# Last loop and MLP of a two-layer decoder: where turned tokens, a root table and rounding stand

## The edit

The first four pairs of turned tokens move from steps 18 and 19 of the loop to step 20, behind the last weighing and the projection of tiles 12 and 13. Weight pieces 14, 15 and 16 move one place later (step 19 has none). An activation that brings in the table of roots moves from step 23 to step 21. The rounding of the tokens' third and fourth quarters, which stood inside the MLP's loop on ScalarE and VectorE, is done by VectorE alone ahead of the loop; the integers of these quarters are then made in MLP steps 3 and 9 rather than 9 and 15. The first maximum uses PSUM bank 4 rather than 7.

```diff
-        FT.update({22: [15, 16], 23: [17]})
+        FT.update({19: [], 22: [14, 15], 23: [16, 17]})
...
-        XT = {18: [0, 1], 19: [2, 3], 22: [4, 5], 23: [6, 7]}
+        XT = {20: [0, 1, 2, 3], 22: [4, 5], 23: [6, 7]}
...
+                if x == 21:
+                    e.activation(f_sq[:, :], f_cl[:, :], ACT.Sqrt)
                 if x == N_C - 1:
-                    e.activation(f_sq[:, :], f_cl[:, :], ACT.Sqrt)
                     root(e, 0, 12, 16)
                     e.activation(f_si[:, :], f_cl[:, :], ACT.Silu)
...
-            maxima(0, 7)
+            maxima(0, 4)
...
-                if n in (1, 7):
-                    token_scaled(n // 6 + 2)
-                if n in (9, 15):
-                    token_integers(n // 6 + 1)
+                if n in (3, 9):
+                    token_integers(n // 6 + 2)
...
-            scale_of(f_am[:, 0:NT], 0, 7)
+            scale_of(f_am[:, 0:NT], 0, 4)
...
-                e.wait_ge(s["f_xa"], g + 1)
-                e.tensor_scalar(x[1], x[1], MAGIC - 128.0, MAGIC + 127.0, ALU.max, ALU.min).then_inc(s["f_xr"], 1)
-
-            token_rounded(0)
-            token_rounded(1)
+                if g < 2:
+                    e.wait_ge(s["f_xa"], g + 1)
+                    e.tensor_scalar(x[1], x[1], MAGIC - 128.0, MAGIC + 127.0, ALU.max, ALU.min).then_inc(s["f_xr"], 1)
+                else:
+                    e.tensor_scalar(x[1], x[1], f_s1[:, 3:4], 127.0, ALU.mult, ALU.min).then_inc(own.sem, 1)
+                    e.wait_ge(own.sem, own.up())
+                    e.tensor_scalar(x[1], x[1], -128.0, MAGIC, ALU.max, ALU.add).then_inc(s["f_xr"], 1)
+
+            for g in range(4):
+                token_rounded(g)
...
-                if n in (4, 10):
-                    token_rounded(n // 6 + 2)
```

## The program it belongs to

```python
z = softmax(mask(qh @ kh.T / 4))                 # _L1_xattn_ref: 16 heads, 64 keys
x = _layernorm(x + (z @ vh) @ wo.T)
# _L1_ffn_ref
def _act_fake_quant(x, clip_factor):
    scale = sigmoid(clip_factor) * max(abs(x)) / 127          # one maximum over all tokens
    return clip(round(x / scale), -128, 127) * scale
xq = _act_fake_quant(x, clip_x)
gate, up = xq @ wq(w_gate).T, xq @ wq(w_up).T                 # wq: weights rounded row by row
h = _act_fake_quant(silu(gate) * up, clip_down)
x = _layernorm(x + h @ wq(w_down).T)
```

## The kernel as it stood

| what | value |
|---|---|
| time, median of 3 runs | 2545.68 us (2544.86 to 2548.36) |
| the profiled execution | 2551.71 us, its span 2548.4 us |
| busy in the span | PE 94%, DVE 64%, ACT 52%, POOL 34% |
| granted TensorE clock, mean | 0.971 |
| from 2460 to 2468 us | PE busy 3.19, DVE 5.18, ACT 5.26 us; clock 0.69 |
| from 2474 to 2498 us, MLP's first half | clock 1.00, 1.00, 0.86, 0.85 in four stretches of 6 us |

### Its profile

The page is one execution under the profiler, slowest core; times in us unless marked ns, Lnnn a source line. Parts: engine busy times, 40 slices in busy tenths (PEclk is TensorE's granted clock), DMA queues, the critical chain, the costliest instruction groups (busy, mean ns, idle before and its releaser), DMA issues.

```text
span 2548.4 us, 35532 instructions
## 1 busy us (share of the span) xinstructions
PE 2387.8 (94%) x13547; PEld 1710.2 (67%) x13556; DVE 1624.9 (64%) x2919; ACT 1314.2 (52%) x2255; POOL 872.9 (34%) x475
## 2 busy tenths in 40 slices
PE   8999998999999999899999999999799999998765
PEld 7555555855555588788898888899556565654542
DVE  5666764666676465877424434435588878887678
ACT  4566554356555344344444444444166656556776
POOL 3777776077777740202202210300140000031223
PEclk9999999999999999899999999999799999999897
DMA  2001001000100210100101101000333333420000
GB/s 81 13 13 26 13 13 46 13 13 13 26 13 26 75 50 1 34 1 17 50 1 34 34 1 42 9 1 1 93 70 88 85 88 87 95 59 21 1 1 33
DMA packets 55513, 88.09 MB, mean 35 GB/s; under 512 B 11944, under 2 KB 35888, under 8 KB 55344
## 3 DMA queue, kind: packets, MB, share of 16 engines
q1 hardware_dynamic: 55072, 85.70, 12.9%
q10 hardware_dynamic: 272, 0.13, 0.0%
HBM read 37.16 MB, written 2.10 MB: 15 GB/s over the span
## 4 chain that ended last, share of the span: by engine, by line
PE 79%; DVE 10%; ACT 6%; issue 2%; POOL 1%; DMA 1%; SPq 1%; another core or an unknown queue 0%; ACTq 0%; DVEq 0%; POOLq 0%
PE PS L85 78%; DVE m_gl L1279 2%; DVE s_nm L1742 2%; ACT a_P L608 2%; ACT a_QS L557 1%; POOL a_sum L780 1%; ACT x_E L2149 1%; DVE x_sm L2227 0%; DVE s_T L1719 0%; DVE s_Zd L1765 0%; PE PS L1080 0%; DVE f_am L2414 0%; ACT f_Hq L2355 0%; DVE x_rd L2202 0%; ACT m_g L1141 0%
## 5 line engine op out<-in xcount | busy, mean ns | idle before, releaser
L1279 DVE TENSOR_TENSOR m_gl<-m_g,m_gh 128x512 fp32r<-128x512 f32 x288 | 267.1, 933 | 382.6 <-ACT m_g L1141 382.6
L780 POOL TENSOR_TENSOR a_sum<-a_sum,a_P 128x1024 f32<-128x1024 f32 x192 | 456.1, 2376 | 69.3 <-ACT a_P L608 45.5
L1138 ACT ACTIVATE m_gh<-PS,cols 128x512 fp32r<-128x512 f32 x288 | 198.3, 689 | 465.4 <-PE PS L85 465.4
L608 ACT ACTIVATE a_P<-PS 128x512 f32<-128x512 f32 x512 | 293.6, 599 | 279.8 <-PE PS L85 269.5
L655 DVE TENSOR_REDUCE a_nm<-PS 128x1 f32<-128x1024 f32 x256 | 301.6, 1217 | 131.2 <-PE PS L85 129.6
L1742 DVE TENSOR_REDUCE s_nm<-PS 128x1 f32<-128x512 f32 x512 | 331.4, 683 | 78.4 <-PE PS L85 75.7
L85 PE MATMUL PS<-m_w2h,m_gh 128*128 128x256 f32 x1152 | 324.6, 282 | 18.8 <-DVE m_gl L1279 18.6
L85 PE MATMUL PS<-m_w2h,m_gl 128*128 128x256 f32 x1152 | 323.0, 280 | 0.0
L85 PE MATMUL PS<-m_w2l,m_gh 128*128 128x256 f32 x1152 | 323.0, 280 | 0.0
L1640 ACT ACTIVATE s_P<-PS 128x1024 f32<-128x1024 f32 x256 | 248.2, 1022 | 107.8 <-PE PS L85 107.4
L85 PEld LDWEIGHTS PS<-m_w2h,m_gh 128*128 128x128 f32 x1152 | 218.0, 189 | 35.0 <-DVE m_gl L1279 23.3
(11 more groups left out here) (311 smaller groups left out, 4170.4 us busy)
## 6 DMA issues: line engine op xcount, KB each, us to landing
m_raw<-in_m_w SPq DMA_DIRECT2D x16, 1024.0 KB, 5.1
s_Q<-s_T SPq DMA_DIRECT2D x128, 128.0 KB, 2.4
s_K<-s_T SPq DMA_DIRECT2D x128, 128.0 KB, 2.4
a_KH<-a_KH SPq DMA_DIRECT2D x64, 128.0 KB, 2.4
a_wr<-in_w_qk SPq DMA_DIRECT2D x16, 256.0 KB, 2.9
X<-in_x SPq DMA_DIRECT2D x4, 512.0 KB, 6.1
a_P<-in_w_v SPq DMA_DIRECT2D x8, 256.0 KB, 5.7
m_raw<-in_c_w SPq DMA_DIRECT2D x2, 1024.0 KB, 9.6
```

The source lines that it names most:

```text
L608: e.activation(a_P[:, g % N_P, half * 512:half * 512 + 512], PS[:, s0 + half, :], ACT.Exp).then_inc(s["a_exp"], 1)
L780: e.tensor_tensor(o[:, :], a_P[:, (g - 1) % N_P, :] if k == 1 else o[:, :], a_P[:, g % N_P, :], ALU.add).then_inc(s["a_add"], 1)
L1138: e.activation(m_gh[r][:, :], PS[:, 4 + n % 3, :], func, bias=cols[:, bcol:bcol + 1]).then_inc(s["m_gh"], 1)
L1279: e.tensor_tensor(m_gl[r][:, :], m_g0[r][:, :], m_gh[r][:, :].bitcast(F32), ALU.subtract).then_inc(s["m_gl"], 1)
```

## Measured

The edit hardly moved the run time (-0.18%).

The changed kernel took 2542.62 us (median of 13 runs, 2539.45 to 2544.43). Beside it the kernel before took 2548.51 us (13 runs, 2541.65 to 2550.21), 2.8 us more than the median of the first three runs. The ratio is 0.9982, with a 95% interval of 0.9974 to 0.9990: 0.18% faster, or 4.6 us of 2548.51 (2.5 to 6.6). The two medians by themselves lie 5.9 us (0.23%) apart, which the interval holds too. The profiled execution of the changed kernel took 2543.54 us, with a span of 2541.7 us and a granted TensorE clock of 0.972.

The account below looks back on a forecast made before the run. In the last 110 us no engine was taken as full; the chain passes from one to another. Terms 0.1 + 1.3 + 4.9 = 6.3 us gained gave 2539.4 us, range 2536.5 to 2542.5.

Parts of the forecast that it names:

- the largest term: MLP's loop: two late roundings, about 2.6 us each on busy VectorE, move into its 3.96 us idle time; 5.2 us leave.
- about 4.9 us net: MLP's loop: 5.2 us of rounding leave, some 0.5 us of silu waiting returns, little more to gain.
- Net 0 to 0.2 us: Ahead of the last LayerNorm: weighing starts about 2.2 us earlier, turned pairs between projections put 2.1 us back.
- The table of roots: After the last four tiles' variances: the root's wait for a 1.28 us table load, hidden in step 21, gains 1.3 us.
- The strongest way to a slower kernel: TensorE at lower clock through MLP's loop: 96 matmuls 41 us against some 30, about 2555 us; slower by over 0.2%: 0.04.

## Afterwards

### Why the prediction was partly wrong

**The main cause of the gain.** VectorE rounded two quarters of the tokens inside the MLP's loop, where it was busy almost without a break: 2.59 and 2.63 us, each from the first of three instructions to the next product. The change moved this into a time in which VectorE had been idle for 3.96 us. With this part alone the kernel took 2543.98 us, ratio 0.9984 (0.9975 to 0.9993), which the intervals do not tell from the whole change's 0.9982 (0.9974 to 0.9990); its loop fell from 35.62 to 30.80 us. The prediction had this mechanism and named it as the largest term. What it did not say is why the price in the loop was so high: about 2.8 of the 5.2 us (an estimate, from 0.79, 0.84, 1.50 and 1.49 us against 0.48 and 0.42 us for the same instructions ahead of the loop) were collisions with GpSimd's products.

**The time was missed by its base and its bound.** 2539.4 us with a range up to 2542.5 us was forecast, 2542.62 us measured. The forecast subtracted 6.3 us from 2545.68 us, the median of three runs; 13 runs of the same kernel gave 2548.51 us. So 2.8 of the 3.2 us by which the time was missed are the distance between two medians of one and the same kernel, and the range left too little for that scatter. The forecast of 0.25% stands against a measured 0.18% (0.10 to 0.26%), so the most likely class, over 0.2% with a chance of 0.66, was narrowly not the one measured; the interval reaches into both. In the two first traces the part of the kernel that the change touches became 6.21 us shorter. That this is close to 6.3 us is luck, as two errors cancelled: the loop gave 0.94 us less than forecast, and the stretch up to the variances of the last four tiles 0.78 us more.

**The step that failed: "about 4.9 us net" in the loop.** This term, 5.2 us of rounding that leave the MLP's loop less 0.5 us of waiting that comes back, with little else to gain, measured 3.96 us. The 5.2 us of rounding did leave (VectorE's time from its first product to the loop's end, less its waits in it, was 28.98 - 0.99 = 27.99 us before and 24.76 - 1.89 = 22.87 us after: 5.12 us). What was mis-sized is what comes back. The forecast was 0.5 us of waiting for silu behind the integers; the traces have 0.70 and 0.45 us there, 1.15 us. Another 0.74 us ahead of VectorE's second product, and 0.26 us from the first scale up to its first (6.64 us before, 6.90 us after), were not in the sum at all. And the loop before was not without a break, as the forecast had it: of its waits, 0.33 and 0.66 us, none is left. Together: 5.12 - 1.15 - 0.74 - 0.26 + 0.99 = 3.96 us. The 0.74 us go with TensorE's clock. In the changed kernel it was granted 0.50 (1.2 GHz) for 5.0 us behind the first gate matmul, and only about 2.95 us before the change; the silu of the step in front of that product waited 0.91 us for TensorE. With the rounding alone the lower clock lasted 3.1 us, that silu waited 0.17 us, VectorE's wait was missing, and the loop gave 4.82 us, 0.86 us more than in the whole change. With the table moved alone the lower clock lasted 4.6 us and that wait was 0.60 us. Putting the integers back to their old steps in the changed kernel left the loop at 31.73 us, against 31.66 us. So the size forecast, 4.9 us, nearly holds for the rounding by itself, though there too by errors that cancel (1.14 us of waiting behind the integers, not 0.5, against 0.99 us of old waits that went); what the sum left out is that the other two parts cost the loop 0.86 us.

**"Net 0 to 0.2 us" from the turned tokens was too small.** The forecast weighed 2.2 us of earlier weighing against 2.1 us of matmuls put between the projections. Measured were 2.46 us earlier and 1.88 us put back (the second pair of projections began 3.74 us after the first, and 1.86 us before the change, an estimate: half of the 3.72 us that the four took), so the last projection ended 0.55 us earlier. The variances came 0.88 us earlier, because VectorE now finishes its work on tiles 12 and 13 while it waits for tile 14; before, that work held the addition of tile 14 back until 2458.53 us, about 1 us behind its projection (an estimate: three quarters of the 3.72 us that four projections took from 2454.76 us).

**The table of roots: 1.3 us forecast, 1.20 us measured.** With the table alone in its new place the gain was 1.48 us, load and activation. In the change 0.28 us of it goes to copies of weight pieces that ScalarE has not finished when the variances are ready. The Trainium skill, page "ScalarE: Activation LUTs", section "What ACT_TABLE_LOAD costs", gives about 1283 ns for the load and about 1380 ns more for a drain. The load agrees (1.28 us); the drain does not show, as the activation in front ended 0.02 us ahead of the load and the next one began 1.30 us after its start.

**What the parts are worth together.** They do not add up. From the projection of tiles 8 and 9 to the end, the rounding alone made the kernel 5.36 us shorter, the moved tokens and table without the rounding 3.47 us, and all of it 6.21 us, 2.62 us less than the two added. Three things make up most of this. Without the rounding part, 1.08 us (1.50 - 0.42) of what the moved tokens and table won was a collision of VectorE with GpSimd that they happened to avoid, and the rounding part removes that instruction from the loop anyway. Next, the kernels in which the table was moved started the MLP with the lower clock for 4.6 to 5.2 us, against 2.95 to 3.1 us in those without it, with which the 0.86 us of the loop go. Ahead of that, the granted clock from the LayerNorm to the first scale was 0.71 and 0.73 in the changed kernel and in the one with all of the change but the rounding, against 0.50 and 0.52 in the kernel before and in the one with the rounding alone: TensorE waited 2.57 us rather than 4.10 us for the last LayerNorm, its clock had not yet fallen when it began to turn the last tokens, and fell later. That the earlier start is what makes the clock rise later, seen from the first gate matmul, was seen in these runs but not tried by itself. Last, 0.5 us lie behind the loop: with the rounding alone VectorE waited 0.55 us for TensorE's fourth tile of the down projection, against 1.08 us before and 0.97 us in the changed kernel, and the first 48 matmuls there took 9.02 us, against 9.77 and 9.44 us (mean granted clock 0.76, against 0.67 and 0.71, over their first 9.77 us). That is one profile, and what raised the clock earlier in it stays open, as do the 0.2 us that are left.

**The strongest way to a slower kernel did not come.** The lower clock through the whole loop, 2555 us, was not seen: after 5.0 us the clock was 1.00 until the loop's last matmul.

### What to carry to other kernels

Work that is not urgent but sits inside a loop on its busiest engine can be moved to that engine's last idle time ahead of the loop, and its true price is read from the loop's timeline, contention with a neighbour included. Before the gain is counted in full, look at what waits next: here waits for silu and TensorE's longer time at the lower clock took 1 us of 5 back. For a change of a quarter of a per cent, three runs of the kernel before are no base for an absolute time, and the range has to hold their scatter.

### What the runs showed that was not expected

A start 0.02 us earlier or 0.22 to 0.25 us later than a GpSimd product decided whether the same VectorE instruction took 0.42 or 1.50 us.

TensorE's clock fell in the third quarter of the loop before (0.51 for 3.4 us, seen in both profiles) behind a pause of 2.55 us. With the table alone, behind the same pause of 2.55 us, it did not fall. One thing that differs is the pause ahead of it in the same loop: 2.18 us against 0.77 us; whether it is the reason was not tried. In the changed kernel neither pause is left, and the clock stayed at 1.00.
